# Second cross attention of a perceiver: latent keys padded from 32 to 128, and another order in one loop

### What does this kernel compute?

```python
def _L1_xattn_ref(latents, context, Wq, Wk, Wv, Wo, q_norm_w, k_norm_w):
    kv = jnp.concatenate([context, latents], axis=1)          # 512 + 32 rows
    q = (latents @ Wq).reshape(bsz, q_len, HEADS, HEAD_DIM).transpose(0, 2, 1, 3)
    k = (kv @ Wk).reshape(bsz, kv_len, KV_HEADS, HEAD_DIM).transpose(0, 2, 1, 3)
    v = (kv @ Wv).reshape(bsz, kv_len, KV_HEADS, HEAD_DIM).transpose(0, 2, 1, 3)
    q = rms_norm(q, q_norm_w)
    k = rms_norm(k, k_norm_w)
    ...
    probs = jax.nn.softmax(scores.astype(jnp.float32), axis=-1).astype(q.dtype)
    out = jnp.einsum('bhgqk,bhkd->bhgqd', probs, v)
    ...
    return out @ Wo
```

### What does the change do?

- The probabilities of a unit get room for 512 + 128 keys; the last 96 columns are cleared once by GpSimd, behind the turn of the second layer's activations. So is the whole buffer of latent values, now of 128 rows; VectorE still writes its first 32.
- The latents' turn gives 128 rows instead of 32, ScalarE copies all 128, and the latents' product runs over 128 rows.
- In the loop p = 2 the queries and latents of the next loop come ahead of the two key products instead of behind them and behind the first unit's turn.
- A new semaphore, `pad_zero`, is waited for once by TensorE and once by VectorE. Buffers in `work` move, and it grows from 5184 to 5376 columns.

```diff
     for p in range(NP):
         fill = extra[p]
         if p < NP - 1:
-            fill = fill[:2] + [("Q", 1, p + 1), ("LN", 1, p + 1)] + fill[2:5] \
+            narrow = [("Q", 1, p + 1), ("LN", 1, p + 1)]
+            fill = (fill[:2] + narrow if p < NP - 2 else narrow + fill[:2]) + fill[2:5] \
                 + [("QT", 1, p + 1), ("LT", 1, p + 1)] + fill[5:] + [("LS", 1, p + 1)]
...
-        Pr = work[:, 0:2 * KLEN].rearrange("p (r k) -> p r k", r=2)
+        PLEN = S + P
+        Pr = work[:, 0:2 * PLEN].rearrange("p (r k) -> p r k", r=2)
...
-        vl = work[0:L, 4160:5184].rearrange("p (r b n) -> p r b n", r=2, b=B)
+        vl = work[:, 4352:5376].rearrange("p (r b n) -> p r b n", r=2, b=B)
...
                 if layer:
+                    if (p, u) == (0, 0):
+                        pe.wait_ge(pad_zero, 1)
                     a = take(("LP", p, u))
-                    pe.transpose(a[0:L, 0:P], Pr[:, n % 2, S:KLEN], ident).then_inc(a_full, 1)
+                    pe.transpose(a[:, 0:P], Pr[:, n % 2, S:PLEN], ident).then_inc(a_full, 1)
...
-                    mm = pe.matmul(o, vl[:, p % 2, b, c], PTl[0:L, n % 2, :], start=False, stop=True)
+                    mm = pe.matmul(o, vl[:, p % 2, b, c], PTl[:, n % 2, :], start=False, stop=True)
...
-                    copy(("LP", p, u), PTl[0:L, r, :], bank(("LP", p, u))[0:L, 0:P])
+                    copy(("LP", p, u), PTl[:, r, :], bank(("LP", p, u))[:, 0:P])
...
             split_lo(1, 2, "V")
+            full(pool, ("sT", 1))
+            link(pool.memset(Pr[:, :, KLEN:PLEN], 0.0))
+            pool.memset(vl[:, :, :, :], 0.0).then_inc(pad_zero, 1)
...
+                    if p == 0:
+                        dve.wait_ge(pad_zero, 1)
                     for b in range(B):
-                        link(dve.tensor_copy(vl[:, p % 2, b, :], a[T + b * L:T + (b + 1) * L, 0:2 * HD]))
+                        link(dve.tensor_copy(vl[0:L, p % 2, b, :], a[T + b * L:T + (b + 1) * L, 0:2 * HD]))
```

More of the change, by code:

```diff
@@ L201, in perceiver @@
         bitw = sb("bitw", [P, 3, D])
-        work = sb("work", [P, 5184])
+        work = sb("work", [P, 5376])
         rows = sb("rows", [P, P])
@@ L232, in perceiver @@
         bW = late[:, 5120:5120 + KT * D].rearrange("p (k n) -> p k n", k=KT)
-        Pr = work[:, 0:2 * KLEN].rearrange("p (r k) -> p r k", r=2)
[L236 to L241, removed]
+        PLEN = S + P
+        Pr = work[:, 0:2 * PLEN].rearrange("p (r k) -> p r k", r=2)
+        PT = work[:, 1280:1280 + 2 * 512].rearrange("p (r k g) -> p r k g", r=2, k=4)
+        PTl = work[:, 2304:2304 + 256].rearrange("p (r g) -> p r g", r=2)
+        qnat = work[:, 2560:2560 + 512]
+        qT = work[:, 3072:3072 + 512].rearrange("p (u g) -> p u g", u=4)
+        oT = work[:, 3584:3584 + 512].rearrange("p (h t) -> p h t", h=8)
+        lat = work[:, 4096:4096 + 256]
         gs, up, mag = [work[0:T, i * I1:(i + 1) * I1] for i in range(3)]
@@ L306, in perceiver @@
         s_done, h_done = sem("s_done"), sem("h_done")
+        pad_zero = sem("pad_zero")
         mag_done, up_copied, gu_done = sem("mag_done"), sem("up_copied"), sem("gu_done")
```

### What did one profiled run look like?

The page is one execution under the profiler, slowest core; times in us unless marked ns, Lnnn a source line. Parts: engine busy times, 40 slices in busy tenths (PEclk is TensorE's granted clock), DMA queues, the critical chain, the costliest instruction groups (busy, mean ns, idle before and its releaser), DMA issues.

```text
span 494.6 us, 7397 instructions
## 1 busy us (share of the span) xinstructions
PE 441.7 (89%) x2856; PEld 331.2 (67%) x2856; DVE 233.4 (47%) x496; ACT 175.3 (35%) x517; POOL 78.9 (16%) x89
## 2 busy tenths in 40 slices
PE   6999999999999799999991039999999999999984
PEld 5596894795796676799990016577656866865652
DVE  4213232233133442899999962133542443643555
ACT  3312412322322434557672002136436326343020
POOL 4311011011012002214032001030133004000001
PEclk9999999999999899999997558999999999999998
DMA  8953302900930983045306000595646513040000
GB/s 302 365 204 114 142 1 85 342 2 1 313 112 5 340 250 119 3 122 154 125 6 235 14 2 0 172 357 195 234 121 225 188 52 119 2 170 1 0 1 11
DMA packets 40290, 64.37 MB, mean 130 GB/s; under 512 B 2398, under 2 KB 20990, under 8 KB 40256
## 3 DMA queue, kind: packets, MB, share of 16 engines
q1 hardware_dynamic: 39776, 63.64, 37.4%
q10 hardware_dynamic: 224, 0.23, 0.2%
q0 software_dynamic: 256, 0.04, 0.0%
HBM read 63.77 MB, written 0.13 MB: 129 GB/s over the span
## 4 chain that ended last, share of the span: by engine, by line
PE 67%; DVE 22%; DMA 4%; ACT 2%; issue 2%; SPq 1%; POOL 1%; POOLq 0%; DVEq 0%
PE bankA L520 28%; PE bankTO L697 6%; PE bankW L714 6%; DVE work L1428 5%; PE bankA L500 5%; DVE work L1414 5%; PE bankS L668 5%; PE bankTO L677 3%; DMA wq_sb<-in_L_attn_w_gate 2%; DMA wq_sb<-in_L_xattn_Wq 2%; DVE small L1416 2%; PE bankW L800 2%; PE bankA L614 2%; PE bankA L565 1%; PE bankTO L701 1%
## 5 line engine op out<-in xcount | busy, mean ns | idle before, releaser
L520 PE MATMUL bankA<-wv_hi,ctx_hi 128*128 128x256 f32 x256 | 74.7, 292 | 0.0
L520 PE MATMUL bankA<-wv_hi,ctx_lo 128*128 128x256 f32 x256 | 72.4, 283 | 0.0
L520 PE MATMUL bankA<-wv_lo,ctx_hi 128*128 128x256 f32 x256 | 72.4, 283 | 0.0
L520 PEld LDWEIGHTS bankA<-wv_hi,ctx_hi 128*128 128x128 f32 x256 | 49.0, 192 | 3.1 <-issue 2.6
L520 PEld LDWEIGHTS bankA<-wv_lo,ctx_hi 128*128 128x128 f32 x256 | 49.1, 192 | 0.6 <-issue 0.5
L520 PEld LDWEIGHTS bankA<-wv_hi,ctx_lo 128*128 128x128 f32 x256 | 49.0, 192 | 0.0
L946 ACT ACTIVATE knat<-bankA 128x128 f32<-128x128 f32 x64 | 16.9, 288 | 66.6 <-PE bankA L520 66.6
L1202 DVE COPY kv<-bankA 128x512 f32<-128x512 f32 (+1 forms) x22 | 14.8, 678 | 50.7 <-PE bankA L520 45.6
L520 PE MATMUL bankA<-wk_hi,ctx_hi 128*128 128x256 f32 x128 | 37.1, 290 | 0.0
L697 PE MATMUL bankTO<-work,kv 128*128 128x128 f32 x256 | 35.7, 283 | 1.0 <-ACT work L1018 0.8
L520 PE MATMUL bankA<-wk_lo,ctx_hi 128*128 128x256 f32 x128 | 36.2, 283 | 0.0
(11 more groups left out here) (229 smaller groups left out, 868.0 us busy)
## 6 DMA issues: line engine op xcount, KB each, us to landing
wo_sb<-in_L_xattn_Wo SPq DMA_DIRECT2D x8, 2048.0 KB, 9.0
wq_sb<-in_L_xattn_Wq SPq DMA_DIRECT2D x7, 2048.0 KB, 8.8
wk_in<-in_L_xattn_Wk SPq DMA_DIRECT2D x8, 512.0 KB, 7.3
wv_in<-in_L_xattn_Wv SPq DMA_DIRECT2D x8, 512.0 KB, 8.2
wq_sb<-in_L_ffn_w SPq DMA_DIRECT2D x12, 256.0 KB, 3.6
wq_sb<-in_L_attn_w_gate SPq DMA_DIRECT2D x10, 256.0 KB, 5.4
wq_sb<-in_L_attn_w_up SPq DMA_DIRECT2D x10, 256.0 KB, 6.1
wq_sb<-in_L_attn_w_down SPq DMA_DIRECT2D x10, 256.0 KB, 4.1
```

The lines of the kernel that those rows point to most:

```text
L520: mm = pe.matmul(dst, st(a, k), mv(b, k), start=(k == 0 and n == 0), stop=(k == KT - 1 and n == 2))
```

### How long did it take before?

| what | value |
|---|---|
| runs | 494.01, 497.44, 497.69 us; median 497.44 |
| profiled execution, span | 494.6 us |
| granted clock of TensorE, mean | 0.958 |
| TensorE, matmuls | 441.7 us busy, 89% |
| VectorE | 233.4 us, 47% |
| ScalarE | 175.3 us, 35% |
| GpSimd | 78.9 us, 16% |
| chain that ended last | PE 67%, DVE 22%, DMA 4%, ACT 2% |

### What was expected?

TensorE was taken to set the end of the second cross attention, working 110.85 of 113.00 us. Terms 3.0 + 2.0 + 0.2 - 0.4 = 4.8 us, so 497.4 - 4.8 = 492.6 us, range 489.5 to 495.8.

### Did it help?

| | before | changed |
|---|---|---|
| median | 496.33 us (7 runs, 494.01 to 497.69) | 492.49 us (7 runs, 491.10 to 492.93) |
| profiled execution, span | 494.6 us | 491.1 us |
| granted clock, mean | 0.958 | 0.958 |

The account below looks back on a forecast made before the run.

Parts of the forecast that it names:

- The main cause: Second cross attention, 16 units: the 32-row output matmul takes 0.41 us against 0.22, the turn behind it 0.59 against 0.44.
- The padding's gross gain: Second cross attention: 0.19 us less in 16 latent products, 3.0 us; 0.15 less behind some 13 of them, 2.0 us.
- the waits: Third loop: queries must free their bank before the keys; up to 1.3 us of wait could appear, 0.4 allowed.
- what is taken from TensorE reaches the end almost whole: Second cross attention: TensorE sets the end, so time taken from its stream should shorten the total almost fully.
- The new order of the third loop: Third loop: queries right behind the equally 64-wide output product leave one change of shape fewer, some 0.2 us saved.
- The way to the other side: 0.41 and 0.59 belong to the product, padding gains nothing, later keys delay ScalarE's copies 1.5 us: 499.0 us; no separate chance.

### Why was the prediction right, and which of its terms were off?

**The main cause was named rightly.** In the second cross attention TensorE hardly rests (110.85 of 113.00 us busy before), and each of 16 units ended its output product with a matmul of 32 rows between matmuls of 128. That cost 0.19 us in the product (two passes 0.41 us instead of 0.22) and 0.15 in the turn behind it (0.59 instead of 0.44). With zeros up to 128 rows both are gone, and the kernel went from 496.33 to 492.49 us. The proof is the kernel with the product on 64 rows and all else changed: 0.41 and 0.59 us came back, and it took 496.92 us, where the kernel before took 496.93 on the same chip. With the product alone padded, and the turn left 32 wide, it took 491.81 us there.

**The forecast of 492.6 us met 492.49, partly by errors that cancel.** It started from the median of three runs, 497.4, and took off 4.8. Seven runs gave 496.33, and the gain was 3.84 us; the four loops of the second cross attention, in which the change acts, got 4.05 us shorter. The start was 1.1 us too high and the gain about 1 us too large, so that the forecast came within 0.1 us is luck.

**The padding's gross gain** was put at 3.0 + 2.0 = 5.0 us. Counted from the chains it is 16 x 0.19 + 12 x 0.15 + 3 x 0.19 = 5.4, the last term for what stands behind the last product of the first three loops: four passes of scores in the first and third (1.91 us before, 1.72 after), four other passes in the second (0.54 and 0.34).

**The term that was mis-sized is the waits.** I allowed 0.4 us, in the third loop, for the bank that the queries must free. There it held: the key product starts 0.5 us later behind the scores than the value product did before, and 0.38 of that is lost, as the second pass comes 1.36 us after the scores' start instead of 0.98. But the shorter stream also ran into waits where nothing was rearranged: of 1.4 us a loop, the first kept only 0.65 and the second 1.12, and the fourth 0.87 of some 1.2. In the second, the value product waits for the queries' bank: its second pass comes 1.25 us after the scores' start, where it was 0.97. In the first, TensorE waits for a bank that VectorE frees when it has normalised the latents, and then for one that ScalarE frees behind its exponentials; so the gain of two units is gone. In the fourth, that of one unit is absorbed on the way over the last unit's softmax, 4.79 us from its scores to the third unit's products in both kernels. In all the waits took some 0.75 + 0.28 + 0.38 + 0.34 = 1.75 us, and not 0.4. I had said that what is taken from TensorE reaches the end almost whole; of the padding's 5.4 us 3.72 did with the old order, about seven tenths.

**The new order of the third loop** (queries behind the output product, ahead of two key products) was put at 0.2 us saved less the wait. The saving was too small by half: alone the order gave nothing, 496.84 us with ratio 0.9992, third loop 32.06 us in both orders, so it saves what its wait costs, 0.38 us. With the padding it is worth 0.33 us in the traces (30.98 us with the old order, 30.65 with the new), too little to show in total times (493.0 and 492.49). The reason: with the padding the old order meets the bank wait too, 0.33 us ahead of the value product, so the new order adds hardly any wait of its own and keeps what it saves.

**The way to the other side** that I named, the costs belonging to the product and not to its height, is ruled out by 0.41 us at 64 rows and 0.22 at 128. (Its time should have read 497.4 + 1.5 = 498.9 us, not 499.0.)

**What I got wrong afterwards:** that ScalarE's wait for a weight transfer ate the gain in the first loop. With the operation that waits moved behind the copy, the first stretch took 39.12 us instead of 39.10.

### What carries over to other kernels?

A short contraction between full ones isn't cheap on this chip: look in the chain for groups whose passes take longer than their neighbours' of the same columns, and try filling them up with zeros to the neighbours' height; part of the way up gave nothing here. Zeros that are cleared once, in an idle stretch, are enough, and only the operands of the product need them. When a saturated stream gets shorter, find its next waits first: three tenths of the gain went there, and an order that merely ties before can pay afterwards. Read what a wait costs from the second pass behind it: a first pass that starts early need not bring the next one forward.

### What did the runs show that I had not expected?

- Height 64 costs exactly what height 32 does: 0.41 us and 0.59 behind it in both.
- A 32-wide stationary tile of full height costs no break: the turn of the latents' probabilities takes 0.11 us with 32 and with 128 columns, and the scores behind it 0.86 before and after. In the kernel before its weight load runs 0.11 us ahead of its matmul, as between tiles of one shape, and so does the scores' load behind it (383.00 and 383.11, then 383.11 and 383.22).
- The 64-wide output product does cost one: the turn behind it takes 0.59 us in the changed kernel too.

```profile
430.15 3.58 PE bankW L720 x16
433.74 0.59 PE bankTO L681 x4
```

- The place in time where the queries of the second cross attention start moved from 323.00 to 326.21 us between kernels whose work up to there differs in nothing but two clearings, while the four loops behind it agree within 0.12 us for kernels of the same product height and order. A change of 1 us is better read in its own stretch than in the total.
